# Routing one position closer behind linear attention, fills on ScalarE, fetches that wait for their own product, read-backs moved

## What was changed

Routing follows linear attention at a distance of 2 and 3 positions in place of 3 and 4, and the stage has 10 steps in place of 11. There are four row buffers in place of three in the first layer. The eight fills move from SyncE to ScalarE, one after each relu of steps 13 to 20. A fetch waits for the landing of the send that last used its slot, by the send's own semaphore; GpSimd confirms nothing. Scatters inside the expert layer follow another order of turns, with those of the last position not before step 11. At the end of an expert layer only the first position's two read-backs are issued there; the next stage's SyncE issues the other six. In softmax attention the load of the expert weights also waits for the last position's maxima.

```diff
@@ linear_attention
-    STEP_COUNT = B + 3
+    STEP_COUNT = B + 2
 # GpSimd, step n
                 if routed(n - 2):
                     route.power(pool, n - 2)
-                if 0 <= n - 4 < route.full:
-                    route.number(pool, n - 4)
+                if 0 <= n - 3 < route.full:
+                    route.number(pool, n - 3)
                     for i in range(2 * T):
-                        route.scatter(pool, n - 4, i)
+                        route.scatter(pool, n - 3, i)
 # ScalarE, step n
-                if routed(n - 3):
-                    route.apply(act, n - 3)
...
-                if routed(n - 3):
-                    route.copy_xT(act, n - 3, ps_x)
+                if routed(n - 2):
+                    route.apply(act, n - 2)
                 if 0 < n <= B:
                     copy_quotients(n - 1)
-                if routed(n - 3):
-                    route.repeat(act, n - 3)
+                if routed(n - 2):
+                    route.copy_xT(act, n - 2, ps_x)
+                    route.repeat(act, n - 2)
 # TensorE, step n
                 if 0 < n <= B:
                     quotient(n - 1)
-                if routed(n - 3):
-                    if routed(n - 4):
-                        pe.wait_ge(route.steps.sem, route.steps.at(n - 4, route.PLACED))
-                    route.turn(pe, n - 3, ps_x)
-                if 0 < n <= B:
                     output(n - 1)
-                if routed(n - 3):
+                if routed(n - 2):
+                    if routed(n - 3):
+                        pe.wait_ge(route.steps.sem, route.steps.at(n - 3, route.PLACED))
+                    route.turn(pe, n - 2, ps_x)
...
-                    route.gate(pe, n - 3, ps_q)
+                    route.gate(pe, n - 2, ps_q)
 # VectorE, step n: read_logits, choose, gates, aim of n - 3 (was n - 4);
 # stats(n - 2) moves from the end of the step to behind read_logits
@@ experts_routed
             def fetch(g, u):
...
-                sp.wait_ge(left.sem, left.at(step(g, u - RING)))
+                if not isinstance(g, int):
+                    gone, _ = sent.of(u)
+                    hold(sp, gone.sem, gone.at(g - 1))
...
-            with sp.Fori(0, GE - 1) as g:
+            for u in range(RING):
+                fetch(0, u)
+            with sp.Fori(1, GE) as g:
                 for u in range(RING):
                     fetch(g, u)
-            route.fill_ends(sp)
-            for u in range(RING):
-                fetch(GE - 1, u)
...
-            hold(sp, left.sem, left.at(STEPS - 1))
-            read_back(sp, 0)
+            all_sent(sp)
+            read_products(sp, k, 0, 0)
 # GpSimd
-            for s in range(-2, SENT * RING):
-                send((s + 2) // RING, (s + 2) % RING)
-                if s % 3 != 2 and waiting:
+            for n in range(SENT * RING):
+                send(n // RING, n % RING)
+                if n % 3 != 1 and waiting and (waiting[0][0] < LAST or n > 10):
                     scatter()
-                if s >= 0:
-                    confirm(s // RING, s % RING)
 # ScalarE
-            for s in range(WOVEN * RING):
+            for s in range(FILLED * RING):
                 relu(s // RING, s % RING)
...
+                if 13 <= s < 13 + E:
+                    route.fill_end(act, s - 13)
...
-            read_back(act, 1)
+            all_sent(act)
+            read_products(act, k, 1, 0)
@@ grouped_attention and soft_attention, SyncE
+            for q in range(1, len(BACK)):
+                for s in range(2):
+                    read_products(sp, k, s, q)
@@ soft_attention, SyncE
+            sp.wait_ge(m_rows[1].sem, m_rows[1].at(B - 1))
             load_weights(sp, io, weights.W1, weights.W2, weights.loaded)
@@ hybrid_kernel
-            route = Routing(st, k, 3, IDLE, B - 3)
+            route = Routing(st, k, 4, IDLE, B - 3)
```

More of the change, by code:

```diff
@@ L422, in _ @@
                     copy_xT(n)
+                    exponent_q(n)
                 if routed(n - 3):
-                    route.apply(act, n - 3)
-                if n < B:
-                    exponent_q(n)
-                if routed(n - 4):
-                    route.exponent(act, n - 4)
+                    route.exponent(act, n - 3)
                 if n < B:
@@ L452, in project @@
                 need(pe, phi, phi.at(n - 1))
-                if routed(n - 4):
-                    pe.wait_ge(route.steps.sem, route.steps.at(n - 4, route.LOGIT))
+                if routed(n - 3):
+                    pe.wait_ge(route.steps.sem, route.steps.at(n - 3, route.LOGIT))
                 pe.matmul(ps_q, k.WqT, xT[:, n % 2, :], start=True, stop=True).then_inc(q_ready.sem, 1)
@@ L497, in _ @@
                     project(n)
-                if routed(n - 4):
-                    route.rank(pe, n - 4, ps_x)
+                if routed(n - 3):
+                    route.rank(pe, n - 3, ps_x)
                 if 0 < n <= B:
                     quotient(n - 1)
-                if routed(n - 3):
-                    if routed(n - 4):
-                        pe.wait_ge(route.steps.sem, route.steps.at(n - 4, route.PLACED))
-                    route.turn(pe, n - 3, ps_x)
-                if 0 < n <= B:
                     output(n - 1)
-                if routed(n - 3):
+                if routed(n - 2):
+                    if routed(n - 3):
+                        pe.wait_ge(route.steps.sem, route.steps.at(n - 3, route.PLACED))
+                    route.turn(pe, n - 2, ps_x)
                     last = min(n, B - 1)
@@ L571, in _ @@
                     add(n - 2)
-                if routed(n - 4):
-                    route.read_logits(dve, n - 4, ps_q)
+                if n == 3:
+                    dve.wait_ge(route.set_up.sem, 5)
+                if routed(n - 3):
+                    route.read_logits(dve, n - 3, ps_q)
+                if routed(n - 2):
+                    dve.wait_ge(added.sem, added.at(n - 2))
+                    route.stats(dve, n - 2)
                 if n in (1, 2):
@@ L576, in _ @@
                     stats(2 * n + 3)
[L577 to L580, removed]
+                if routed(n - 3):
+                    route.choose(dve, n - 3)
                 if 0 < n <= B:
@@ L584, in _ @@
                     phi_q(n)
-                if routed(n - 4):
-                    route.gates(dve, n - 4)
-                    route.aim(dve, n - 4, ps_x)
+                if routed(n - 3):
+                    route.gates(dve, n - 3)
+                    route.aim(dve, n - 3, ps_x)
                 if 0 < n <= B:
@@ L591, in _ @@
                     phi_k(n)
[L592 to L595, removed]
+                if n == route.full + 3:
                     route.early_table(dve)
@@ L929, in fill_idle, with fill_end, read_products @@
                      self.fill[:, E:E + self.idle, :]).then_inc(self.filled.sem, 16)
[L931 to L936, removed]
+    def fill_end(self, eng, e):
+        if e == 0:
+            eng.wait_ge(self.ends_set.sem, 1)
+            eng.wait_ge(self.set_up.sem, 5)
+        at = eng.value_load(self.fill_at[0:1, e:e + 1], min_val=0, max_val=E * REGION - P)
+        eng.dma_start(self.k.sorted_rows[bass.ds(at, P), :], self.fill[:, e, :]).then_inc(self.filled.sem, 16)
     def all_filled(self, sp):
         sp.wait_ge(self.filled.sem, 16 * (E + (1 if self.idle else 0)))
+def read_products(eng, k, s, q):
+    first, last = BACK[q]
+    src = k.products[(s * B + first) * S:(s * B + last) * S, :].rearrange("(j p) f -> p j f", p=P)
+    eng.dma_start(k.back[:, s, first * T:last * T, :], src).then_inc(k.came_back[q], 16)
 def load_weights(sp, io, W1, W2, loaded):
@@ L958, in experts_routed @@
     GE, GS = route.sure // RING, STEPS // RING
-    WOVEN, SENT = 2, 4
+    WOVEN, FILLED, SENT = 2, 3, 4
     LAST = B - 1
@@ L975, in experts_routed @@
         sent = Ring([Signal(sem, 16, STEPS // RING * earlier) for sem in k.products_sent])
-        left = st.counter("products_left", 1, RING)
         turned, rT_ready = st.counter("rows_turned"), st.counter("rT_ready", 1, 2)
@@ L986, in step, with all_sent @@
             return g * RING + u
[L988 to L991, removed]
+        def all_sent(eng):
+            for u in range(RING):
+                gone, _ = sent.of(u)
+                eng.wait_ge(gone.sem, gone.at(GS - 1))
         @block.sync
@@ L1033, in send @@
                 hold(pool, product_ready.sem, product_ready.at(step(g, u)))
-                u = u % RING
                 full, _ = sent.of(u)
@@ L1037, in send @@
                                         product[:, u, :], None).then_inc(full.sem, 16)
[L1039 to L1042, removed]
             scatter()
@@ L1047, in _ @@
                 scatter()
-            for s in range(-2, SENT * RING):
-                send((s + 2) // RING, (s + 2) % RING)
-                if s % 3 != 2 and waiting:
+            for n in range(SENT * RING):
+                send(n // RING, n % RING)
```

(18 more changed lines are left out.)

## The computation

```python
q_phi, k_phi, v_h = elu(q) + 1, elu(k) + 1, split_heads(v)
KV = einsum('bhsd,bhse->bhde', k_phi, v_h)
out = einsum('bhsd,bhde->bhse', q_phi, KV) / (einsum('bhsd,bhd->bhs', q_phi, k_phi.sum(2)) + EPS)
x = x + out @ Wo.T + bo
...
# mixture of E = 8 experts, two per row; h = layernorm(x)
logits = h @ Wr
# gate 1/(1+e), e/(1+e) of the two best logits, e = exp(second - first)
y = sum over the two experts of gate * (relu(h @ W1[e]) @ W2[e])
x = x + y
```

## The kernel as it stood

| what | value |
|---|---|
| median of three runs | 1716.57 us (1709.67 to 1719.26) |
| profiled execution, its time | 1713.48 us |
| its span | 1711.7 us |
| linear attention | until about 154 us |
| first expert layer, first fetch to last product sent | 157.6 to 347 us, 72 steps |
| second expert layer | 755.7 to 935 us, 72 steps |
| window 300 to 320 us (first layer, fed): PE busy, products, granted clock | 19.54 us, 10, 1.00 |
| window 220 to 240 us: PE busy, products, granted clock | 11.36 us, 4, 0.67 |
| scatters into sorted_rows (L852, 128 of them): busy and idle before | 127.5 us and 38.5 us |

### Its profile

The page is one execution under the profiler, slowest core; times in us unless marked ns, Lnnn a source line. Parts: engine busy times, 40 slices in busy tenths (PEclk is TensorE's granted clock), DMA queues, the critical chain, the costliest instruction groups (busy, mean ns, idle before and its releaser), DMA issues. The chain is left out here.

```text
span 1711.7 us, 34830 instructions
## 1 busy us (share of the span) xinstructions
PE 1326.3 (77%) x11164; PEld 856.3 (50%) x11165; DVE 1048.4 (61%) x3094; ACT 801.5 (47%) x1366; POOL 856.2 (50%) x1275
## 2 busy tenths in 40 slices
PE   5775769938988888866897378888899977957486
PEld 4654769912333333346897223333455545734364
DVE  3674424439887878634443767766766525759765
ACT  1552212212666666641222156666555547634374
POOL 3276544535435555554454567676633305456242
PEclk9996889965999999978999579898999998988798
DMA  6111222264333333312223200000000000000001
GB/s 189 34 37 51 57 65 62 62 173 99 78 69 71 81 82 83 115 37 52 69 64 86 69 1 1 1 2 1 2 2 2 2 1 1 1 1 1 1 1 50
DMA packets 86690, 79.50 MB, mean 46 GB/s; under 512 B 11775, under 2 KB 76543, under 8 KB 86240
## 3 DMA queue, kind: packets, MB, share of 16 engines
q1 hardware_dynamic: 67538, 52.43, 12.2%
q0 software_dynamic: 8704, 17.97, 3.2%
q10 hardware_dynamic: 10300, 7.20, 1.7%
HBM read 46.07 MB, written 31.48 MB: 45 GB/s over the span
## 5 line engine op out<-in xcount | busy, mean ns | idle before, releaser
L1472 ACT ACTIVATE grp_pt<-ps 128x1024 f32<-128x1024 f32 (+2 forms) x320 | 244.8, 800 | 213.9 <-PE ps L1549 135.8
L2445 DVE TENSOR_REDUCE soft_mx<-ps 128x2 f32<-128x1024 f32 (+3 forms) x256 | 201.4, 819 | 51.6 <-PE ps L2248 49.9
L1036 POOL DMA_INDIRECT products<-moe_product,moe_rows_in x144 | 146.5, 1017 | 163.7 <-DVE moe_product L1158 148.5
L2126 ACT ACTIVATE arena<-ps 128x768 f32<-128x768 f32 (+1 forms) x192 | 166.9, 882 | 92.0 <-PE ps L2281 88.8
L1068 ACT ACTIVATE moe_hid<-ps 128x512 f32<-128x512 f32 x144 | 85.3, 598 | 260.9 <-PE ps L1098 198.2
L1098 PE MATMUL ps<-moe_rT,moe_W_now 128*128 128x128 f32 x1152 | 165.3, 290 | 22.7 <-DVE moe_rT L1150 13.7
L2027 POOL TENSOR_SCALAR_AFFINE_SELECT arena<-arena 128x256 f32<-128x256 f32 (+1 forms) x192 | 93.2, 487 | 145.5 <-ACT arena L2126 144.6
L1098 PEld LDWEIGHTS ps<-moe_rT,moe_W_now 128*128 128x128 f32 x1152 | 150.7, 204 | 28.4 <-DVE moe_rT L1150 14.5
L1569 PE MATMUL ps<-grp_pt,grp_vpad 128*32 128x160 f32 (+4 forms) x2048 | 146.5, 395 | 18.3 <-POOL grp_pt L1414 18.2
L852 POOL DMA_INDIRECT sorted_rows<-route_row,route_target x128 | 127.5, 996 | 38.5 <-issue 30.2
L1414 POOL TENSOR_SCALAR_AFFINE_SELECT grp_pt<-grp_pt 128x256 f32<-128x256 f32 (+1 forms) x192 | 106.0, 560 | 79.2 <-ACT grp_pt L1472 78.0
(11 more groups left out here) (365 smaller groups left out, 2826.7 us busy)
## 6 DMA issues: line engine op xcount, KB each, us to landing
moe_rows_in<-sorted_rows SPq DMA_DIRECT2D x144, 65.0 KB
route_stacks<-soft_scratch_k SPq DMA_DIRECT2D x32, 192.0 KB
soft_scratch_q<-soft_parts SPq DMA_DIRECT2D x16, 192.0 KB, 2.8
route_stacks<-soft_scratch_q SPq DMA_DIRECT2D x32, 96.0 KB
soft_scratch_k<-soft_parts SPq DMA_DIRECT2D x14, 192.0 KB, 2.9
products<-moe_product,moe_rows_in POOLq DMA_INDIRECT x144
x<-in_x SPq DMA_DIRECT2D x4, 512.0 KB, 6.7
route_W<-in_W SPq DMA_DIRECT2D x1, 2048.0 KB, 8.6
```

Of the source, the lines that this page charges most:

```text
L1036: pool.indirect_dma_start(k.products, bass.IndirectOffsetOnAxis(rows_in[:, u, DEST_COL:DEST_COL + 1].bitcast(U32), 0), product[:, u, :], N ...
L1472: act.activation(at.pair(pt[:, s % 2, :], pair, seg)[:, :, 0:w], ring[(chunks_before(m) + c) % 2][:, :, 0:w], ACT.Exp, scale=scale).then_i ...
L2126: act.activation(LATENT.pair(pt[:, s % 2, :], pair, seg)[:, :, 0:w], ring[second_turn(n, c) % RING3][:, :, 0:w], ACT.Exp, scale=scale).the ...
L2445: ins = dve.tensor_reduce(mx[:, tile, half, :, r], ring[first_turn(n, d) % RING3][:, :, at:at + keys], AX.X, ALU.max)
```

## Timing with the edit

New time over old: 1.004, so close to no change.

The change made the kernel slower: 1721.26 us (median of 30 runs, 1713.46 to 1724.89) against 1713.6 us before (30 runs), ratio 1.004 with a 95% interval of 1.003 to 1.0051. The profiled execution of after was among its shortest, 1713.62 us with a span of 1711.8 us; the profile of before had 1713.48 and 1711.7. So the two traces show where the time moved, not the 7.7 us between the medians.

The account below looks back on a forecast made before the run. The prediction took TensorE to bound a fed expert layer's step and GpSimd to pace linear attention. Its terms, 8 + 6 + 6 - 2 = 18 us saved, gave 1699 us, with a range of 1685 to 1712.

Parts of the forecast that it names:

- GpSimd sets the pace: Linear attention: eight scatters of about 1.3 us and a power chain on GpSimd make 13 us per position.
- 10 us won at the front: Linear attention: the first scatter, at 92.32 us, comes one position earlier, about 10 us.
- as much lost at the end: Linear attention's end: the 11 us tail from last power chain to last target no longer hides under scatters, giving everything back.
- a tighter loop: Linear attention: the shorter distance makes the routing loop tighter, 2 us lost.
- the way to a slower kernel: Linear attention: power-chain-to-target latency exceeds 13 us, TensorE stalls, later read-backs delay both attentions: 1726 us; slower by over 0.5%: 0.06.
- Fills and fetches: Expert layers: fills cost nothing on ScalarE, fetches wait for their own product alone; 8 us first layer, 6 us second.
- Read-backs: Expert layers' ends: one read-back per queue opens the next stage about 4 us earlier, counted as 3 us twice.
- the sum: Whole kernel: 8 + 6 for the expert layers, 6 for read-backs, -2 for linear attention, 18 us saved.

## Review

### Why the prediction was wrong

The forecast was 1699 us, 18 us saved; the kernel became slower by 0.4%, some 7 us. Linear attention was forecast to lose 2 us and lost about 18. A position below is one sequence of 512 rows; linear attention takes them one after another, and the routing for the expert layer follows some positions behind.

- **Main cause: the order of TensorE's work in a position of linear attention.** The change puts the routing's transposes and gating products behind linear attention's output. Before, the transposes filled part of TensorE's wait for VectorE's division of the attention's quotients, and ScalarE's copy of the transposed rows ran in it too; after, the wait stays empty (2.02 us) and transposes, copy and gating follow one another, 2.3 us, ahead of the next position. At the full clock this made the end of a position 1.5 us longer, and the lower clock that came with it made it more (below). With this order alone put into the kernel before (on TensorE, and on ScalarE for the two copies that hang on it), its routing no closer than it was, the kernel took 1.1% longer (ratio 1.011, 1.009 to 1.013) and the expert layer began at 176.8 us in place of 157.6. The whole new linear attention put into the kernel before cost 1.05% (0.7 to 1.39). No run kept the closer routing with the old order.

- **Where the clock fell, it made up the larger share.** The positions before ran at a mean granted clock of 0.94 to 1.00; with the new order alone in the kernel before, positions 3 to 5 ran at 0.80 to 0.87, and in the changed kernel four of the positions 2 to 6 at 0.71 to 0.78. In position 4, with the same work, TensorE was busy for 12.47 us in place of 9.21: 3.3 of the 4.9 us by which the position grew. In the changed kernel TensorE's idle time at the division ended with the granted clock at 0.50, where before it stayed at 1.00. Windows of one microsecond at the division, before (columns: stretch and its length in us, busy time and instructions of PE, weight loads, DVE, ACT and POOL, granted clock, DMA share, GB/s):

```profile
86.00:87.00 1.00, 0.00 (x0) 0.00 (x0) 0.97 (x4) 1.00 (x3) 0.00 (x0) 1.00 0.00 0
87.00:88.00 1.00, 0.87 (x5) 0.49 (x5) 0.96 (x3) 0.26 (x2) 0.00 (x0) 1.00 0.00 0
```

and in the changed kernel, with the nine microseconds that followed:

```profile
85.00:86.00 1.00, 0.14 (x1) 0.14 (x2) 0.96 (x4) 1.00 (x4) 0.88 (x1) 1.00 0.02 8
86.00:87.00 1.00, 0.73 (x5) 0.35 (x4) 0.97 (x2) 1.00 (x3) 0.70 (x2) 0.95 0.13 42
87.00:88.00 1.00, 0.31 (x1) 0.32 (x2) 0.12 (x1) 0.63 (x2) 0.97 (x1) 0.50 0.08 25
...
88.00:97.00 9.00, 8.22 (x34) 7.24 (x34) 3.43 (x26) 1.72 (x3) 7.05 (x8) 0.50 0.16 52
```

  For some ten microseconds the output, the routing and the next position's first products ran at 1.2 GHz. Four of the positions 2 to 6 held such a stretch and took 15.9 to 18.4 us. Why one position fell and another didn't is open, for the lengths of the two idle stretches don't tell them apart. With 2.02 and 0.63 us the changed kernel's position 5 stayed at the full clock and its output products took 1.16 us; with the same at the same place, but the scatters one position later, they took 2.08 us:

```profile
116.75 0.66 PE L479 MATMUL ps<-pack,lin_quot 128*128 128x128 f32 x4 [1.98 <-DVE lin_quot L553]
...
118.30 2.08 PE L485 MATMUL ps<-pack,lin_aT 128*128 128x128 f32 x8 [0.67 <-ACT lin_aT L417]
```

  The Trainium skill, page "TensorE: Matmul & The Clock Gate", section "HAM oscillation — how this bites in real kernels", describes a kernel whose waits between bursts of matmuls put the engine back to the lower clock every time. The trace agrees that it happens position after position (0.71 to 0.78 in four of them, against 1.00 in positions 3 to 6 before), but the idle stretches here, 1.70 and 0.95 us, are shorter than the waits in that section.

- **The failed step.** "GpSimd sets the pace" of linear attention at 13 us per position: that held from position 6 on alone. Positions 2 to 5 took 10.3 to 11 us, with TensorE busy for 8.1 to 9.2 us of each and GpSimd waiting 20.5 us for their statistics. So I took the time of a position as given and priced the closer routing by GpSimd's queue: 10 us won at the front, as much lost at the end, 2 us for a tighter loop. The reordering on TensorE, plain in the diff, was never followed through a position. With the scatters alone put one position later, so that GpSimd no longer waited for targets and had its last power chain ahead of the last scatters, the time stayed the same, 1721.2 us; the power chain still ended at 157.9 us (160.2 in the change, 143.0 before), since the positions gave it its statistics late. What I had named as the way to a slower kernel, TensorE stalled by 4 us in each of five positions because targets come too late after the power chain, came near in size for another reason: positions 2 to 6 grew by 24 us together, and the rest of the stage, one step shorter, took 6 us less. The Trainium skill, page "PSUM — Partial Sum Buffer", section "Engine vs sequencer instructions", says that matmuls start and complete in program order. The traces agree: behind the gating's wait of 0.78 us stood transposes of the next position, whose rows ScalarE had written 4 us before, and TensorE took them up only after the gating.

- **A smaller part was right in kind.** Linear attention did come to wait for the newest position's power chain, on ScalarE, where the quotients' copy stood behind the normalising: TensorE was idle for 4.11 us in position 2. With that copy put first, the kernel took 1.0021 of the time before (1.0 to 1.0042) in place of 1.004, and the stretch from position 2 to the first expert fetch was 3.4 us shorter.

- **Fills and fetches: right.** 14 us were forecast for the two expert layers. They became 7.8 and 10.2 us shorter, 18 together. With linear attention left as it was and the rest of the change kept the kernel took 1699.6 us, 0.9919 (0.9884 to 0.9954) of the time before. How much the fills, the fetches' own wait and the scatters' new order brought wasn't tried apart.

- **Read-backs: wrong.** Moving six of the eight read-backs into the next stage was to bring 3 us twice; alone in the kernel before it measured 1.0003 (0.9985 to 1.0021). From the first read-back's issue the stage opened 2.7 us earlier, but SyncE needed 13.45 us to issue the six (8.74 us at the second layer's end), and the second position's first add came 4.4 us later than before.

So in place of the sum's 8 + 6 for the expert layers, 6 for the read-backs and -2 for linear attention, the runs show about 14 to 18, 0, and -18. One thing is open: in the kernel with the new order alone, position 5 took 17.4 us, with 3.4 us in which VectorE waited although the quotient product had ended on TensorE by the profile. So part of that run's loss isn't explained by the order as laid out here.

### What to carry to other kernels

When a diff moves a piece of work on an engine that works in order, lay one period of that engine out before and after and ask which wait the piece used to fill and what now stands behind it; here the distance in positions was the smaller question. Then look at the clock of the stretch: idle time that an order opens can cost more in slower matmuls than in itself. Find the engine that sets a period in each phase of the loop separately, for a pace read from the late positions said nothing here about the early ones. Before moving DMA issues from two queues to one, look at how long such issues hold the queue, for the price varied between two places of the same program.

### What the runs showed of the hardware

- TensorE's granted clock fell to 0.50 in the changed kernel after idle stretches of 1.70 and 0.95 us with about a microsecond of work between them, and stayed there for some ten microseconds. The lengths of the stretches don't decide it: at the same place the clock stayed at 1.00 after 2.02 and 0.63 us and fell after 1.98 and 0.67 us (with the scatters later); it stayed after 1.70 and 0.47 us before and fell after 1.72 and 0.47 us with the quotients' copy put first.
- The same eight output products took 1.16 us at the full clock and 2.08 us after such a fall.
- Moved to one queue, six read-backs took 13.45 us to issue at the first layer's end and 8.74 us at the second's (2.2 and 1.5 us each), and seven took 14.39 and 11.14 us in the changed kernel; four each on two queues at once took 3.95 and 5.13 us, and 4.29 and 5.57 us, about 1 to 1.4 us each.
- A fill of 128 rows took 0.34 to 0.41 us to issue on ScalarE, where two activations with a fill between them stood 0.5 us apart. In SyncE's queue a fill came every 1.0 to 1.2 us with its register load, of which the DMA instruction itself took at most 0.64 us.
